# An attention kernel with a key bias: the bias row summed from scaled weight rows, with one product of ones in V, and two V tiles rounded ahead of the key terms

**Profiler page.** One profiled execution on the slowest core, in us unless ns is written; L12 is line 12 of the kernel. 1 busy time (PEld: TensorE's weight loads), 2 busy tenths in 40 slices (PEclk: granted clock), 3 DMA queues, 4 the chain that ended last, 5 costly groups with the idle time before them and its releaser, 6 DMA issues.

```text
span 2128.4 us, 29313 instructions
## 1 busy us (share of the span) xinstructions
PE 2117.0 (99%) x9311; PEld 1748.9 (82%) x9311; DVE 1646.8 (77%) x3791; ACT 784.5 (37%) x1420; POOL 627.8 (29%) x406
## 2 busy tenths in 40 slices
PE   8999999999999999999999999999999999999999
PEld 6888888888888888888888888888888888888887
DVE  7877787777878768788778877778777787777855
ACT  5242342523325243342433424334252342523321
POOL 3240423404243042431414214042240423304222
PEclk9999999999999999999999999999999999999999
DMA  6333223233232333233331333323333323233211
GB/s 163 65 94 80 66 94 79 79 79 85 80 72 79 93 85 88 51 89 89 84 94 40 103 75 99 79 58 100 66 92 79 69 89 79 79 79 90 69 40 60
DMA packets 214348, 172.08 MB, mean 81 GB/s; under 512 B 7400, under 2 KB 204016, under 8 KB 206192
## 3 DMA queue, kind: packets, MB, share of 16 engines
q1 hardware_dynamic: 213184, 170.69, 31.9%
q10 hardware_dynamic: 1072, 0.53, 0.1%
HBM read 137.63 MB, written 33.55 MB: 80 GB/s over the span
## 4 chain that ended last, share of the span: by engine, by line
PE 97%; DVE 1%; DMA 0%; SPq 0%; ACT 0%; issue 0%; DVEq 0%
PE work L907 22%; PE work L908 22%; PE work L909 22%; PE o_ps L907 11%; PE o_ps L908 11%; PE o_ps L909 11%; DMA xn<-in_x_dram 0%; DVE prob L717 0%; DVE xn L659 0%; DVE hT_lo L723 0%; SPq L246 0%; DVE stats L579 0%; DVE unused L670 0%; DVE res L776 0%; ACT hT_hi L453 0%
## 5 line engine op out<-in xcount | busy, mean ns | idle before, releaser
L809 DVE TENSOR_TENSOR prob<-e_sb,prob 128x512 f32<-128x512 f32 x256 | 223.2, 872 | 267.4 <-ACT e_sb L506 266.1
L907 PE MATMUL work<-hT_hi,uT_hi 128*128 128x512 f32 x1024 | 398.3, 389 | 0.0
L908 PE MATMUL work<-hT_lo,uT_hi 128*128 128x512 f32 x1024 | 398.3, 389 | 0.0
L909 PE MATMUL work<-hT_hi,uT_lo 128*128 128x512 f32 x1024 | 398.3, 389 | 0.0
L907 PE MATMUL o_ps<-v_hi,pT_hi 128*128 128x512 f32 x1024 | 398.3, 389 | 0.0
L908 PE MATMUL o_ps<-v_lo,pT_hi 128*128 128x512 f32 x1024 | 398.3, 389 | 0.0
L909 PE MATMUL o_ps<-v_hi,pT_lo 128*128 128x512 f32 x1024 | 398.3, 389 | 0.0
L375 POOL TENSOR_TENSOR prob_sum<-prob 128x512 f32<-128x512 f32 x32 | 41.5, 1298 | 1034.1 <-DVE prob L809 1034.1
L375 POOL TENSOR_TENSOR prob_sum<-prob_sum,prob 128x512 f32<-128x512 f32 x192 | 263.7, 1373 | 225.5 <-DVE prob L809 225.5
L506 ACT ACTIVATE e_sb<-work,s_col 128x512 f32<-128x512 f32 x256 | 175.6, 686 | 392.1 <-PE work L909 391.5
L747 DVE STREAM_TRANSPOSE prob<-adj_in 128x512 f32<-128x512 f32 x256 | 280.6, 1096 | 0.0
(11 more groups left out here) (97 smaller groups left out, 3045.6 us busy)
## 6 DMA issues: line engine op xcount, KB each, us to landing
adj_in<-in_adj_dram SPq DMA_DIRECT2D x256, 256.0 KB, 4.6
res<-in_x_dram SPq DMA_DIRECT2D x32, 1024.0 KB, 4.8
xn<-in_x_dram SPq DMA_DIRECT2D x126, 256.0 KB, 5.5
out_dram<-res SPq DMA_DIRECT2D x31, 1024.0 KB, 3.9
adj_in<-in_L_gnn_Wk_w_dram SPq DMA_DIRECT2D x4, 256.0 KB, 7.1
adj_in<-in_L_gnn_Wq_w_dram SPq DMA_DIRECT2D x4, 256.0 KB, 7.3
res<-in_L_gnn_Wv_w_dram SPq DMA_DIRECT2D x2, 512.0 KB, 8.0
out_dram<-res SPq DMA_DIRECT2D x4, 256.0 KB, 2.8
```

Of the source, the lines that this page charges most:

```text
L809: dve.tensor_tensor(prob[:, u % RING], e_sb[:, u % 2], prob[:, u % RING], ALU.mult).then_inc(prob_ready, 1)
L907: pe.matmul(out_ps, lhs_hi, rhs_hi, start=first, stop=False)
L908: pe.matmul(out_ps, lhs_hi, rhs_lo, start=False, stop=False)
L909: return pe.matmul(out_ps, lhs_lo, rhs_hi, start=False, stop=last)
```

**Starting point.**

- median of 3 runs: 2131.14 us (2131.11 to 2131.66)
- the profiled execution: 2130.22 us, its span 2128.4 us
- TensorE busy: 2117.0 us, 99% of the span
- VectorE, ScalarE, GpSimd busy: 77%, 37%, 29%
- chain that ended last: TensorE 97%
- granted TensorE clock, mean: 1.0 of full speed

**Reference program.**

```python
h = maximum(layernorm(x), 0)
query, keyt, value = h @ Wq.T + bq, h @ Wk.T + bk, h @ Wv.T + bv
weight = adj * exp(query @ keyt.T)
weight = weight / weight.sum(axis=2, keepdims=True)
x + weight @ value
```

**Change tried.** Before, TensorE made the row c in the prologue, from four products of a spread bq (128 x 128 a chunk) with the chunks of Wk, summed in PSUM. Now ScalarE scales each chunk of Wk by its part of bq, GpSimd adds the four scaled chunks, and TensorE makes c with one float32 product of ones, between V tiles 3 and 4, beside the products for a. ScalarE copies c out there, behind the rounding of the third and fourth quarters of M, and the first key term waits for it. V tile 2 has no wait for c any more. Three Wv transposes follow one another instead of two, since the bank of c is free. VectorE does tiles 4 to 7 of the normalisation strictly one by one, and writes the lo parts of V tiles 0 and 1 among them; each later lo part stands two places earlier among the key terms.

```diff
@@ -58,9 +58,11 @@
     V_BANK = U_BANK
     MEAN_AT, VAR_AT = 64, 128
 
-    WV_BANK = (0, 2, 0, 2)
+    WV_BANK = (0, 2, 1, 0)
     SUM_BANK_0 = 3
-    C_BANK, BIAS_BANK = 1, 2
+    BIAS_BANK = 2
+    A_AT, C_AT = 0, 1
+    EARLY = 2
 
 
     x_blocks = x.rearrange("b (M a c m) (g j) -> b M g c m a j", M=HALVES, a=QUADS, m=TPH, g=QUADS)
@@ -131,10 +133,9 @@
         wk_in = adj_in[:, 0].rearrange("p (c e) q -> p c (e q)", c=CH)
         wq_in = adj_in[:, 1].rearrange("p (c e) q -> p c (e q)", c=CH)
         wv_in = res
-        bq_rep = e_sb[:, 0].rearrange("p (c r) -> p c r", c=CH)
-        wq_bk = e_sb[:, 1]
-        bk_rows = (spare[:, :], prob_sum[:, :], prob[:, 2], prob[:, 3])
-        mT_full = (prob[:, 2], prob[:, 3], prob_sum[:, :], spare[:, :])
+        wk_bq, wq_bk = e_sb[:, 0], e_sb[:, 1]
+        bq_row, bk_row = prob_sum[:, :], spare[:, :]
+        mT_full = (prob[:, 2], prob[:, 3], spare[:, :], prob_sum[:, :])
 
 
         work = ctx.enter_context(nc.psum_tensor("work", [P, 4, BANK], F32))
...
@@ -332,8 +334,8 @@
             sp.dma_start(bv_rep[:, :], bv.rearrange("(a d) -> a d", a=1).partition_broadcast(P)
                          ).then_inc(bv_loaded, 16)
 
-            sp.wait_ge(c_done, 1)
             sp.wait_ge(mT_done, 1)
+            sp.wait_ge(bq_rows_ready, CH)
             sp.wait_ge(bk_rows_ready, CH)
             load_adj(0, 0)
             load_adj(0, 1)
...
@@ -404,19 +406,28 @@
                 pool.wait_ge(rstd_ready, half + 1)
                 shifts(norm_blocks(half))
 
-            def add_bias_rows(c):
+            def add_bk_row(c):
                 pool.wait_ge(bk_rows_ready, c + 1)
                 if c > 1:
 
                     pool.wait_ge(wq_bk_ready, c - 1)
-                pool.tensor_tensor(wq_bk, bk_rows[0] if c == 1 else wq_bk, bk_rows[c], ALU.add
-                                   ).then_inc(wq_bk_ready, 1)
-
+                pool.tensor_tensor(wq_bk, wq_bk, bk_row, ALU.add).then_inc(wq_bk_ready, 1)
+
+            def add_bq_row(c):
+                pool.wait_ge(bq_rows_ready, c + 1)
+                if c > 1:
+
+                    pool.wait_ge(wk_bq_ready, c - 1)
+                pool.tensor_tensor(wk_bq, wk_bq, bq_row, ALU.add).then_inc(wk_bq_ready, 1)
+
+            add_bk_row(1)
             first_normalisation(0)
-            add_bias_rows(1)
+            add_bq_row(1)
+            add_bq_row(2)
+            add_bk_row(2)
             first_normalisation(1)
-            add_bias_rows(2)
-            add_bias_rows(3)
+            add_bq_row(3)
+            add_bk_row(3)
             for e in range(CH):
                 pool.wait_ge(mT_hi_ready, e + 1)
...
@@ -457,12 +468,25 @@
                 act.wait_ge(v_done, TILES * b + i + 1)
                 act.activation(v_hi[:, i], work[:, V_BANK[i]], ACT.Copy).then_inc(v_hi_ready, 1)
 
-            def key_bias_rows(c):
+            def scaled_wq(c):
 
                 act.wait_ge(wqk_loaded[c], 32)
-                act.activation(bk_rows[c].rearrange("q (e p) -> q e p", e=CH),
+                if c > 1:
+
+                    act.wait_ge(wq_bk_ready, c - 1)
+                row = wq_bk if c == 0 else bk_row
+                act.activation(row.rearrange("q (e p) -> q e p", e=CH),
                                wq_in[:, c].rearrange("q (p e) -> q e p", e=CH), ACT.Copy, scale=bk_col[:, c:c + 1]
                                ).then_inc(bk_rows_ready, 1)
+
+            def scaled_wk(c):
+
+                act.wait_ge(wqk_loaded[c], 32)
+                if c > 1:
+
+                    act.wait_ge(wk_bq_ready, c - 1)
+                act.activation(wk_bq if c == 0 else bq_row, wk_in[:, c], ACT.Copy, scale=bq_col[:, c:c + 1]
+                               ).then_inc(bq_rows_ready, 1)
 
             def weights_hi(e):
 
...
@@ -471,11 +495,16 @@
                 act.activation(mT_hi[:, e].rearrange("q (e p) -> q e p", e=CH), features, ACT.Copy
                                ).then_inc(mT_hi_ready, 1)
 
-            def query_terms():
-
+            def bias_terms():
+
+                act.wait_ge(c_done, 1)
+                for g in range(QUADS):
+                    rows = slice(g * SQ, (g + 1) * SQ)
+                    act.activation(c_block[rows, :], o_ps[rows, C_AT, g * P:(g + 1) * P], ACT.Copy
+                                   ).then_inc(c_ready, 1)
                 act.wait_ge(a_done, 1)
-                act.activation(a_col[:, :], o_ps[:, 0, 0:CH], ACT.Copy).then_inc(a_ready, 1)
-                act.activation(bqk[:, :], o_ps[:, 0, CH:CH + 1], ACT.Copy).then_inc(a_ready, 1)
+                act.activation(a_col[:, :], o_ps[:, A_AT, 0:CH], ACT.Copy).then_inc(a_ready, 1)
+                act.activation(bqk[:, :], o_ps[:, A_AT, CH:CH + 1], ACT.Copy).then_inc(a_ready, 1)
                 act.wait_ge(a_ready, 2)
 
             def weight_hi(e):
...
@@ -484,12 +513,12 @@
 
             def graph(b, following, first=False):
                 for i in range(TILES):
-                    if not first or i > 0:
+                    if not first or i >= EARLY:
                         values_hi(b, i)
-                    if first and 1 <= i < CH:
+                    if first and i in (2, 3):
                         weights_hi(i)
-                    if first and i == CH - 1:
-                        query_terms()
+                    if first and i == 3:
+                        bias_terms()
                 for g in range(GROUPS):
                     act.wait_ge(uT_done, GROUPS * b + g + 1)
                     half, c = divmod(g, CH)
...
@@ -529,41 +558,39 @@
             act.wait_ge(biasT_done, 1)
             act.activation(bias_col[:, :], work[:, BIAS_BANK, 0:2 * CH], ACT.Copy).then_inc(biasT_ready, 1)
             act.wait_ge(biasT_ready, 1)
-            for c in range(CH):
-                act.activation(bq_rep[:, c], ones[:, :], ACT.Copy, scale=bq_col[:, c:c + 1]
-                               ).then_inc(bq_rep_ready, 1)
-            key_bias_rows(0)
-            key_bias_rows(1)
+            for c in range(2):
+                scaled_wq(c)
+                scaled_wk(c)
             first_normalised(0)
+            weight_hi(0)
+            weight_hi(1)
+            first_hidden_hi(0)
+            weight_hi(2)
             first_normalised(1)
-            weight_hi(0)
-            first_hidden_hi(0)
-            weight_hi(1)
+            weight_hi(3)
+            scaled_wk(2)
             first_hidden_hi(1)
+            scaled_wq(2)
             first_normalised(2)
-            weight_hi(2)
-            weight_hi(3)
+            scaled_wk(3)
             first_hidden_hi(2)
             first_normalised(3)
+            scaled_wq(3)
             first_hidden_hi(3)
-            key_bias_rows(2)
-            key_bias_rows(3)
             first_normalised(4)
             first_normalised(5)
+            act.wait_ge(mT_done, 1)
+            weights_hi(0)
             first_hidden_hi(4)
-            act.wait_ge(c_done, 1)
-            for g in range(QUADS):
-                rows = slice(g * SQ, (g + 1) * SQ)
-                act.activation(c_block[rows, :], work[rows, C_BANK, g * P:(g + 1) * P], ACT.Copy
-                               ).then_inc(c_ready, 1)
+            weights_hi(1)
             first_normalised(6)
             first_hidden_hi(5)
             values_hi(0, 0)
+            values_hi(0, 1)
             first_normalised(7)
             first_hidden_hi(6)
-            act.wait_ge(mT_done, 1)
+            act.wait_ge(wk_bq_ready, CH - 1)
             act.wait_ge(wq_bk_ready, CH - 1)
-            weights_hi(0)
             first_hidden_hi(7)
 
             graph(0, True, first=True)
...
@@ -663,6 +690,7 @@
 
                 for n in blocks:
                     if n == 0:
+                        dve.wait_ge(c_ready, QUADS)
                         dve.wait_ge(xn_ready, xn_normalised(b, BLOCKS))
                     else:
 
...
@@ -783,8 +811,10 @@
 
             def graph(b, following, first=False):
                 for i in range(TILES):
-                    if not first or i > 0:
+                    if not first:
                         values_lo(b, i)
+                    elif i + EARLY < TILES:
+                        values_lo(b, i + EARLY)
                     key_terms(b, range(i * QUADS, (i + 1) * QUADS))
                 dve.wait_ge(a_ready, 2)
                 for g in range(GROUPS):
...
@@ -860,39 +890,31 @@
             mean_sums(0, 1)
             dve.wait_ge(rstd_ready, 1)
             normalise(first_by_vector(0))
-            normalise(first_by_vector(1))
             first_transpose(0)
-            first_transpose(1)
             wvT_low(0)
             first_hidden_lo(0)
             wvT_low(1)
+            wvT_low(2)
+            normalise(first_by_vector(1))
+            first_transpose(1)
+            wvT_low(3)
             deviations(0, sum_bank, 1)
             first_hidden_lo(1)
             normalise(first_by_vector(2))
             first_transpose(2)
-            wvT_low(2)
```

(72 more changed lines are left out.)

**Estimate beforehand.** TensorE, busy 99% of the span, was taken as the bound; of an ideal 3.7 us saved, 2.4 us would be given back, leaving 1.3 us: 2129.8 us, range 2127.4 to 2132.2.

**Outcome.** About level: a run takes 0.15% more time than it did.

The changed kernel takes 2133.99 us (median of 22 runs) against 2130.99 us (22 runs of the kernel before): a ratio of 1.0015 with a 95% interval of 1.0009 to 1.0020, 3.0 us slower. The profiled execution took 2133.74 us, its span is 2131.9 us, 3.5 us more than before.

The account below looks back on a forecast made before the run.

Parts of the forecast that it names:

- The bound: TensorE, busy for 99% of the span; at most holes and bias products in the first graph's prologue and V stage can be won.
- 3.7 us of holes and products on TensorE: First graph's prologue and V stage: ideal saving, 1.6 + 1.1 + 1.9 - 0.9 us.
- 2.4 us for all that VectorE and ScalarE would do later: Estimated give-back: later hT_lo of the last tiles, and V tile 7 waiting for V tile 3's lo part.
- The second pair of row products: In TensorE's chain before V: removing this pair saves its 1.88 us, unlike the first pair, which saves nothing.
- The wait for the copy of c: At V tile 2, TensorE's 1.6 us standstill for row c is taken away.
- The one product of ones: On TensorE, the new product that makes c costs half a pair, about 0.9 us.
- The wait for a lo part: In the V stage, TensorE's 1.1 us wait should go, since two lo parts are written early.
- The collision with GpSimd: Three more GpSimd adds stand in the way of VectorE's normalisation; no size of its own given.
- strongest way to the other side: Serial chain through VectorE and ScalarE delays the key terms 4 us more than allowed: 2133.8 us; slower overall given 0.04.
- the likeliest case of the three: Time the same within 0.2% of the kernel before: chance 0.90, against faster 0.06 and slower 0.04.

**Why the prediction was wrong.**

The forecast was 2129.8 us, 1.3 us faster, with a range of 2127.4 to 2132.2; the kernel takes 2133.99, 3.0 us more than before. The main cause is that VectorE's chain of work to the end of V in the first graph grew longer, and the largest part of this that a run shows by itself is VectorE's new order for tiles 4 to 7. Normalised strictly one by one, each of these four tiles makes VectorE wait 0.7 to 0.8 us for ScalarE's rounding (2.9 us in all; before, one wait of 0.7 us, at tile 3), and the last V tiles wait for VectorE. Put alone into the kernel before, this order cost 2.4 us (ratio 1.0011, 1.0002 to 1.0020); taken back out of the changed kernel, the time was 2132.34 us, 1.7 less than the changed kernel's median.

Such differences of medians are known only to about 2 us, but the profiles tell the same more sharply. In all eight profiled executions the time less the start of U is 2073.26 to 2073.30 us, so the start of U decides. The way to it falls into three stretches, in us: from VectorE's statistics of the second half of x, which begin once it has landed, to tile 4's normalisation; from there to the end of tile 7's lo part; and on to U.

| profiled kernel | statistics to tile 4 | tile 4 to the end of tile 7's lo part | from there to U |
|---|---|---|---|
| before | 16.89 | 12.08 | 12.21 |
| before, with the one-by-one order alone | 16.87 | 14.68 | 11.99 |
| changed | 19.76 | 15.47 | 8.32 |
| changed, the old order put back | 20.69 | 12.91 | 8.00 |
| changed, without GpSimd's three more adds | 19.81 | 13.49 | 8.31 |
| changed, lo part of V tile 3 ahead of the key terms | 21.74 | 15.46 | 6.29 |

The rows of the middle stretch, in the kernel before and in it with the one-by-one order alone:

```profile
32.64 2.19 DVE L659 TENSOR_SCALAR xn<-xn,minus_mean,rstd 128x128 f32<-128x128 f32 x4
...
42.73 1.99 DVE L723 SCALAR_TENSOR_TENSOR hT_lo<-prob,hT_hi 128x512 fp32r<-128x512 f32 x2
```

```profile
33.71 0.60 DVE L659 TENSOR_SCALAR xn<-xn,minus_mean,rstd 128x128 f32<-128x128 f32 x2
...
47.70 0.69 DVE L723 SCALAR_TENSOR_TENSOR hT_lo<-prob,hT_hi 128x512 fp32r<-128x512 f32 x1 [0.70 <-ACT hT_hi L453]
```

There the order adds 2.60 us where it is put in and saves 2.56 where it is taken out, and leaving out the adds saves 1.98. From before to after the stretches change by +2.87, +3.39 and -3.89 us; with x landing 1.18 us later in the changed kernel's execution that is the 3.55 by which U starts later.

Point by point:

- The bound was named wrongly, and this is the step that failed first. The prediction read "99% busy", counted 3.7 us of holes and products on TensorE as won, and allowed 2.4 us for all that VectorE and ScalarE would do later. In the V stage of the first graph the end was already set by VectorE: the chain of work before runs through its normalisation, transposes and lo parts up to V tile 5. From VectorE's second statistics to the end of the lo part of tile 7 it took 28.97 us before and 35.23 after, 6.3 more, and the way from there to U, 3.9 us shorter, won only part of that back. What TensorE saves in front of such a chain is waited for behind it.
- The second pair of row products, 1.9 us, was to be saved. It was not. Before, VectorE worked out the second half's variance at 28.92 us, just ahead of the pair (29.10), so the pair did stand in the way of V; after, x landed 1.18 us later, more of VectorE's work stood in front of the variance, and it came at 31.53. So TensorE stood 1.8 us in the pair's place and began V at 31.76 us, before at 30.42, and ran its first matmuls at a granted clock of 0.50; V tile 0 took 1.14 us longer. Yet none of this made the loss while VectorE's order stood: with the hole filled by products of ones the clock stayed at 1.0 and the kernel took 2135.21 us, and with the variance moved earlier, so that V began at 29.77 us, it took 2134.52. With the old order put back it does count: TensorE then has no wait behind the start of V, and U still starts 0.55 us later than before.
- The wait for the copy of c, 1.6 us, did go: V tiles 1 to 3 took 1.83 us less. The one product of ones cost 0.86 us, as forecast (0.9).
- The wait for a lo part, 1.1 us, was to go and became two of 2.4 us in all. The prediction saw the mechanism (the lo part of V tile 3 behind the first four key terms, these behind the copy of c, that behind the rounding of M), and put 2.4 us on everything given back. V tiles 4 to 7 alone took 2.04 us more than before, instead of 1.1 less. With the lo part of V tile 3 put ahead of the key terms, tile 7's wait vanished and the kernel took 2132.75 us.
- The collision with GpSimd was mentioned and not priced. GpSimd's three more adds push its other work beside VectorE's normalisation: that of tile 4 took 2.59 us beside an add for the other bias row and the lo part of M's first quarter, and 0.59 without the three adds. Without them, which leaves out most of the sum for c, the kernel took 2131.62 us, 2.4 less than the changed kernel's median. The Trainium skill, page "SBUF — State Buffer", section "SBUF: two separate sides", says that GpSimd shares a pair of ports with a VectorE instruction in a two-port mode, or with two SBUF inputs against a GpSimd instruction that reads SBUF, as an exclusive lock held for the whole instruction; the trace fits it, though it does not show the mode: the normalisation that began at 36.69 us ended at 39.28, when GpSimd's last instruction of that run had ended at 39.20.

The prediction's strongest way to the other side, a serial chain through VectorE and ScalarE that makes 2133.8 us, is what came about; that time lay outside the range, for want of a sum: four tiles with a hand-over of 0.7 us each could have been read off the one wait of 0.7 us that the kernel before has. That the time would stay within 0.2% of the kernel before, the likeliest case of the three, holds for the ratio of 1.0015, at the end of its interval barely.

What stays open: the first stretch grew by 2.87 us, about as much as the order adds, and no run takes it apart, so that the new order is the largest part is shown among the parts that were run alone; VectorE's work up to tile 3 was reordered too, and GpSimd's and ScalarE's with it. That the two early lo parts are what shortened the last stretch by 3.89 us is argued from the order of the work, not tested alone. The order and the adds (2.6 and 2.0 us) are more than the middle stretch's 3.39, though the changed kernel has one lo part more in it; the kernel before had slow pieces of its own there (2.19 us for the normalisation of two tiles, 1.99 for two lo parts), and no run says which of them went. How much of V's later start is due to x landing later in the profiled execution (second statistics at 16.93 us, before at 15.75; 15.88 to 18.12 in the other executions, whose loads are the same) can't be told from one profile.

**What to carry to other kernels.**

Before pricing a hole on the busiest engine, follow the chain of waits back from that hole's end: where another engine's chain sets it, work taken off the busy engine comes back as waiting. Two engines that hand tiles to each other need the next tile's work put between the hand-over and the answer; one by one, every tile costs the other engine's latency, here 0.7 us. Adds moved to GpSimd are not free while VectorE runs on the same chain: here they made one normalisation 2.0 us longer. And a limit that costs nothing today, as the late V did here, sets the end once the longer chain is cut.

**What the runs showed of the hardware.**

The granted TensorE clock fell to 0.50 behind some short holes in the first graph and not behind others. It fell behind the hole of 1.8 us before V in the changed kernel (0.50 from 32 to 34 us), and behind the hole for Wv in several of the experiments (after 3.7 us, 0.50 from 22 to 24 us, in the run without the adds; after 1.5 us, 0.50 from 22 to 24 us, in the kernel before with the one-by-one order). It stayed at 1.00 behind the changed kernel's hole of 3.1 us for Wv and behind one of 1.7 us before V in the run with the lo part of V tile 3 ahead, and the kernel before, whose longest hole there is 1.6 us, shows 1.00 up to U. So the length of the hole alone does not tell. The Trainium skill, page "TensorE: Matmul & The Clock Gate", section "Part 1: The HAM clock gate", states that the full clock is granted for activity and taken back after idling; these rows agree in that each fall stands behind an idle stretch.
